# Gated and low modes through DRAM, an inverse DFT in each FFN tile, normalisation inside the groups, attention last

### What does this kernel compute?

```python
xn = _layernorm(x)                                   # x: (8, 4096, 1024)
# mixer s, on chunks of 64 tokens
Xh = rfft(xn in chunks of 64)                        # 33 modes for each chunk and feature
A_r, A_i = block_causal_attention(Xh[:4].real), block_causal_attention(Xh[:4].imag)
H_r, H_i = causal_conv(Xh[4:].real), causal_conv(Xh[4:].imag)   # depthwise 7 taps, gelu, 1024x1024
g = sigmoid(mean(chunk) @ gate_w.T)
A_high = complex(H_r * g, H_i * g) + Xh[4:]
A_low  = alpha * complex(A_r, A_i) + (1 - alpha) * Xh[:4]
s = irfft(concat(A_low, A_high), 64)
# FFN with block-quantised operands (blocks of 32, 3 bits)
h = gelu(q(xn) @ q(w_fc).T + b_fc)                   # 4096 hidden
g2 = silu(q(h) @ q(w_proj).T + b_proj)
out = x + s * g2
```

### Which lines change?

- The blocks of groups 1 to 3 are normalised and transformed inside the group before theirs; only the first 8 blocks come ahead of the groups. The mode buffers hold two groups.
- The gate is computed for each group. Attention and its output projection come after the four groups, before the FFN.
- The first-product weights are quantised in the groups, the second-product weights mostly beside attention, with ScalarE making the absolute values and VectorE bf16 maxima.
- The products of the groups, gated, go to DRAM (`hg_s`, bf16), and so do the low modes (`lo_s`). `load_hm` gathers 125 rows of them for one block, with six transfers, and `pe_irfft` is now one product per half with the matrix `Wv`. It runs inside the FFN, into the half of PSUM that the second product of that block had used. `s` is no longer stored.
- The final operations of a block read `s` from PSUM.

Cut to its core ("..." where lines are left out):

```diff
@@ sync
+    def load_hm(e, n):
+        k, a = n // 2, n % 2
+        if n >= 1:
+            e.wait_ge(t_y, n)
+        rows = Hm.ap()
+        e.dma_start(out=rows[0:58, :], in_=hg_s[k, 58 * a:58 * a + 58, 0:D]) \
+            .then_inc(hm_ld, 16)
...
         for i in range(NT):
             if i + 2 < NT:
                 load_x(e, 2 * i + 4)
             if i >= 1:
-                store_out(e, 2 * i - 2)
-                load_sx(e, 2 * i - 1)
-                store_out(e, 2 * i - 1)
-                load_sx(e, 2 * i)
+                n = 2 * i - 2
+                load_hm(e, n + 1)
+                store_out(e, n)
+                load_x2(e, n + 2)
+                load_hm(e, n + 2)
+                store_out(e, n + 1)
+                load_x2(e, n + 3)
             if i + 2 < NT:
                 load_x(e, 2 * i + 5)
@@ tensor
     def pe_irfft(e, n):
-        k, a = n // 2, n % 2
-        e.wait_ge(v_h, 2 * k + 2)
-        if n >= 1:
-            e.wait_ge(s_s2, n)
...
+        e.wait_ge(hm_ld, 96 * (n + 1))
+        if n < NSUB - 4:
+            e.wait_ge(v_u, n + 1)
+        elif n < NSUB - 2:
+            e.wait_ge(s_gelu, 16 * NT)
+        else:
+            e.wait_ge(v_vf, n - 1)
         for hf in range(2):
-            bk = bankB(2 + hf)
...
+            last = e.matmul(y_slot(n)[:, 512 * hf:512 * hf + 512], Wv.ap(),
+                            Hm.ap()[:, 512 * hf:512 * hf + 512], start=True, stop=True)
         last.then_inc(t_y, 1)

     def tensor_program(e):
         e.wait_ge(fp_ld, 16)
-        for n in range(NSUB):
+        for n in range(8):
             pe_dft(e, n)
         e.wait_ge(cst_ld, 16 * NCST)
+        for g in range(4):
+            for z in range(16):
+                pe_conv(e, g, z)
+                if z == 8 and g >= 1:
+                    pe_gate(e, g)
+                if z == 12:
+                    pe_wtr(e, 4 * g)
+            for q in range(4):
+                k = 4 * g + q
+                n = 8 * g + 8 + 2 * q
...
+                    pe_gbc(e, k)
+                    pe_pw(e, k, 0)
+                if g < 3:
+                    pe_dft(e, n)
...
         pe_qkv(e)
-        pe_gate(e)
...
         pe_oproj(e)
...
         pe_xtr(e, 1)
         pe_ffn(e)

     def pe_fc(e, i):
         e.wait_ge(s_xev, 2 * i + 2)
+        if i == 0:
+            e.wait_ge(s_lo, 4)
         for q in range(16):
...
+            if i >= 2 and q in (5, 11):
+                pe_irfft(e, 2 * i - 4 + q // 11)
...
     def pe_proj_chunk(e, i, c):
         if c == 0 and i >= 1:
-            e.wait_ge(v_u, 2 * i)
+            e.wait_ge(v_vf, 2 * i)
@@ vector
     def dve_t1(e, n):
-        e.wait_ge(sx_ld, 32 * (n + 1))
-        e.scalar_tensor_tensor(s_t.ap(), x2_t.ap(), rstd_t.ap()[:, n:n + 1], s_t.ap(),
+        e.wait_ge(t_y, n + 1)
+        e.wait_ge(x2_ld[n % 2], 16 * (n // 2 + 1))
+        e.scalar_tensor_tensor(y_slot(n), x2_t[n % 2].ap(), rstd_t.ap()[:, n:n + 1], y_slot(n),
                                op0=AluOpType.mult, op1=AluOpType.add)
+        e.drain()

     def dve_v(e, n):
-        e.scalar_tensor_tensor(s_t.ap(), s_t.ap(), nmr_t.ap()[:, n:n + 1], th_t.ap(),
-                               op0=AluOpType.add, op1=AluOpType.mult)
+        e.scalar_tensor_tensor(th_t.ap(), y_slot(n), nmr_t.ap()[:, n:n + 1], th_t.ap(),
+                               op0=AluOpType.add, op1=AluOpType.mult).then_inc(v_vf, 1)
         e.drain()

     def dve_o(e, n):
-        e.tensor_tensor(s_t.ap(), s_t.ap(), x2_t.ap(), op=AluOpType.add) \
+        e.tensor_tensor(x2_t[n % 2].ap(), x2_t[n % 2].ap(), th_t.ap(), op=AluOpType.add) \
             .then_inc(v_out, 1)

     def dve_ffn(e):
...
                 if i >= 1:
-                    n = 2 * i - 2
-                    if q == 0:
-                        dve_y(e, n)
-                        dve_y(e, n + 1)
-                    if q == 3:
-                        dve_u(e, n)
-                        dve_t1(e, n)
-                        e.drain()
-                    if q == 4:
-                        dve_v(e, n)
-                    if q == 5:
-                        dve_o(e, n)
-                    if q == 11:
-                        dve_u(e, n + 1)
-                        dve_t1(e, n + 1)
-                        e.drain()
-                    if q == 12:
-                        dve_v(e, n + 1)
-                    if q == 13:
-                        dve_o(e, n + 1)
+                    if q in (3, 9):
+                        dve_u(e, n + q // 9)
+                    if q in (6, 12):
+                        dve_t1(e, n + q // 12)
+                        dve_v(e, n + q // 12)
+                    if q in (6, 13):
+                        dve_o(e, n + q // 13)
@@ scalar (unchanged in the FFN's steps)
                 if i >= 1:      # now: 1 <= i < NT - 1
                     if q == 1:
                         act_th(e, 2 * i - 2)
                     if q == 8:
                         act_th(e, 2 * i - 1)
```

More of the change, by code:

```diff
@@ L51, in make_consts @@
     wi[32] = 0.0
[L52 to L68, removed]
+    Wv = np.zeros((128, 128), np.float32)
+    for h in range(2):
+        cols = slice(64 * h, 64 * h + 64)
+        Wv[29 * h:29 * h + 29, cols] = wr[4:33]
+        Wv[58 + 28 * h:58 + 28 * h + 28, cols] = wi[4:32]
+        Wv[114 + 4 * h:114 + 4 * h + 4, cols] = wr[0:4]
+        Wv[122 + 3 * h:122 + 3 * h + 3, cols] = wi[1:4]
+    Sel = np.zeros((65, 16 * 29), np.float32)
+    for ch in range(16):
+        Sel[ch, 29 * ch:29 * ch + 29] = 0.5
+        Sel[32 + ch, 29 * ch:29 * ch + 29] = 0.5
+    Sel[64] = 0.5
     cid = np.arange(128) // 4
@@ L141, in build_program @@
     ow_ld = sem("ow_ld")
-    pw_ld = sem("pw_ld")
+    pwr_ld = sem("pwr_ld")
+    pwi_ld = sem("pwi_ld")
+    hg_st = [sem("hg_st0"), sem("hg_st1")]
+    lo_st = sem("lo_st")
+    hm_ld = sem("hm_ld")
+    s_wab = sem("s_wab")
+    v_wab = sem("v_wab")
     v_gm = sem("v_gm")
@@ L225, in build_program @@
     acc_t = sb("acc_t", (128, 512), BF16, es_f)
+    Hm = sb("Hm", (128, D), BF16, es_f)
+    xa_t = sb("xa_t", (128, 1024), F32, es_f)
+    xqT_t = sb("xqT_t", (128, 8 * TT), BF16, es_f)
+    x2_t = [sb("x2_t%d" % k, (128, 1024), F32, es_f) for k in range(2)]
+    es_th = ExitStack()
+    th_t = sb("th_t", (128, 1024), F32, es_th)
+    es_th.close()
+    xi_t = sb("xi_t", (128, 1024), BF16, es_f)
     rsb_t = sb("rsb_t", (128, 256), BF16, es_f)
@@ new lines, in build_program @@
+    cp_i = []
+    for k in range(2):
+        cp_r.append(sb("cp_r%d" % k, (128, 8 * 16 * LR), BF16, esM))
+        cp_i.append(sb("cp_i%d" % k, (128, 8 * 16 * LI), BF16, esM))
+    dwdg = sb("dwdg", (128, 112 * 128), BF16, esM)
+    Hbr = sb("Hbr", (128, 8 * 16 * LR), BF16, esM)
+    Fp = sb("Fp_sb", (128, 128), BF16, esM)
+    es_pw = ExitStack()
+    pwr = sb("pwr_sb", (128, 8 * D), BF16, es_pw)
+    pwi = sb("pwi_sb", (128, 8 * D), BF16, es_pw)
+    es_pw.close()
+    QT = sb("QT", (128, 8 * 512), BF16, esM)
@@ new lines, in build_program @@
+    KT = sb("KT", (128, 2 * 512), BF16, esM)
+    V1 = sb("V1", (128, 16 * 65), BF16, esM)
+    Pex = sb("Pex", (128, 2 * 1536), BF16, esM)
+    PT = sb("PT", (128, 1536), BF16, esM)
+    Ob = sb("Ob", (128, 512), BF16, esM)
+    Lo = sb("Lo", (128, 4 * D), BF16, esM)
+    mx = sb("mx", (128, 16), F32, esM)
+    nb = sb("nb", (128, 16), F32, esM)
+    rc = sb("rc", (128, 8), F32, esM)
+    at_pad = sb("at_pad", (128, 464), F32, esM)
+    gow = sb("gow", (128, 8 * D), BF16, esM)
+    Hbi = sb("Hbi", (128, 8 * 16 * LR), BF16, esM)
@@ L321, in dft_slot, with y_slot @@
     def dft_slot(n):
-        ps = psA if n % 4 < 2 else psB
+        lo = 0 if n < 8 and n % 2 == 1 else 1024
+        return psB.ap()[:, lo:lo + 1024]
+    def y_slot(n):
+        ps = psA if n >= NSUB - 4 else psB
         return ps.ap()[:, 1024 * (n % 2):1024 * (n % 2) + 1024]
@@ L390, in sync_program @@
                 "u p x -> p u x")).then_inc(wf_ld[b], 16)
-        for n in range(POS_FC[15] + 1, NSEQ):
+            load_wu(e, b + 21)
+            store_wu(e, b + 19)
+        for n in range(23, NSEQ):
+            load_wu(e, n + 2)
             store_wu(e, n)
@@ L395, in sync_program @@
         load_x(e, 2)
-        e.wait_ge(wq_st[0], 16 * NSEQ // 2)
+        for mt in range(4):
+            e.wait_ge(s_lo, mt + 1)
+            e.dma_start(out=lo_s[mt], in_=Lo.ap()[:, D * mt:D * mt + D]).then_inc(lo_st, 16)
         e.wait_ge(wq_st[1], 16 * NSEQ // 2)
[L398 to L401, removed]
+        e.dma_start(out=bpj_t.ap(), in_=bpj_h).then_inc(b_ld, 16)
+        e.wait_ge(v_wfree, NSEQ)
+        load_x2(e, 0)
+        load_x2(e, 1)
+        for p in range(2):
+            e.wait_ge(hg_st[p], 16 * 8)
+        e.wait_ge(lo_st, 16 * 4)
+        e.wait_ge(t_fc, 1)
+        load_hm(e, 0)
         load_x(e, 3)
-        load_sx(e, 0)
         for i in range(NT):
@@ new lines, in pool_hg @@
+    def pool_hg(e, k):
+        e.wait_ge(v_h, 2 * k + 2)
```

(261 more changed lines are left out.)

498 lines of the change are left out of this document (206 added, 292 removed).

### What did one profiled run look like?

How to read it: one execution, slowest core, us unless ns; L and a number is a source line. 1 busy time by engine, 2 the same in 40 slices (tenths; PEclk the granted TensorE clock), 3 DMA queues, 4 the chain that set the end, 5 groups by cost and what they waited for, 6 DMA issues and landing times.

```text
span 1526.8 us, 24578 instructions; the slowest of 8 cores (1520.6 to 1526.8 us)
## 1 busy us (share of the span) xinstructions
PE 1321.8 (87%) x8667; PEld 842.2 (55%) x8672; DVE 1048.9 (69%) x1360; ACT 693.5 (45%) x1345; POOL 44.1 (3%) x79
## 2 busy tenths in 40 slices
PE   1238566999999947899999999999999999999967
PEld 1224333545454516757757756756756756766723
DVE  3466778986868413676686686686777677777664
ACT  3683437444444225635536535635635624634600
POOL 2120000000000000000000000000000000000000
PEclk9999557999999968899999999999999999999989
DMA  9979623564656558102122122122112123122113
GB/s 193 221 212 219 144 84 123 170 223 160 235 167 223 188 197 264 64 29 98 56 70 97 56 70 98 56 70 97 57 69 104 50 70 103 51 69 98 51 47 124
DMA packets 50168, 182.34 MB, mean 119 GB/s; under 512 B 5400, under 2 KB 7808, under 8 KB 45952
## 3 DMA queue, kind: packets, MB, share of 16 engines
q1 hardware_dynamic: 36048, 144.08, 28.5%
q0 software_dynamic: 14000, 36.70, 9.5%
HBM read 141.96 MB, written 50.33 MB: 126 GB/s over the span
## 4 chain that ended last, share of the span: by engine, by line
PE 76%; DMA 8%; ACT 6%; DVE 4%; issue 2%; DVEq 2%; SPq 1%; POOL 0%; ACTq 0%; POOLq 0%
PE psA L789 27%; PE psB L807 26%; PE psA L651 6%; DMA xt<-x 4%; PE psB L675 3%; PE psA L675 3%; DMA xa_t<-x 3%; PE psB L822 2%; PE psB L694 1%; PE psA L516 1%; ACT xnb_t L1203 1%; PE psA L773 1%; PE psB L690 1%; ACT dwdg L1383 1%; PE psB L575 1%
## 5 line engine op out<-in xcount | busy, mean ns | idle before, releaser
L789 PE MATMUL psA<-xqT_t,WfcT 128*128 128x256 bf16 x4096 | 456.1, 275 | 9.3 <-ACT xqT_t L1287 5.3
L789 PEld LDWEIGHTS psA<-xqT_t,WfcT 128*128 128x128 bf16 x4096 | 403.6, 99 | 62.4 <-issue 9.9
L807 PE MATMUL psB<-WpjT,hq_t 128*128 128x512 bf16 x1920 | 421.4, 379 | 0.0
L807 PEld LDWEIGHTS psB<-WpjT,hq_t 128*128 128x128 bf16 x1920 | 186.7, 98 | 216.7
L1297 ACT ACTIVATE h_t<-psA,bfc_t 128x256 f32<-128x256 f32 x512 | 215.1, 474 | 177.9 <-PE psA L789 171.9
L927 DVE TENSOR_TENSOR acc_t<-acc_t,ab_t 128x512 bf16<-128x512 bf16 x224 | 95.3, 425 | 137.9 <-ACT ab_t L1308 120.9
L949 DVE TENSOR_TENSOR hq_t<-h_t,rsb_t 128x2048 int16<-128x2048 f32 x64 | 146.5, 2289 | 39.3 <-PE psB L807 37.2
L1308 ACT ACTIVATE ab_t<-h_t 128x512 bf16<-128x512 f32 x256 | 160.6, 634 | 5.4 <-DVE acc_t L927 5.4
L1313 ACT ACTIVATE xa_t<-xa_t,nmr_t,rstd_t 128x1024 f32<-128x1024 f32 x32 | 39.6, 1238 | 184.4 <-DMA xa_t<-x 184.4
L881 DVE TENSOR_REDUCE wam<-wst 128x64 f32<-128x2048 f32 x32 | 94.4, 2949 | 0.5 <-issue 0.5
L953 DVE TENSOR_TENSOR hq_t<-hq_t,scb_t 128x2048 bf16<-128x2048 int16 x64 | 78.4, 1225 | 6.2 <-issue 0.4
(11 more groups left out here) (143 smaller groups left out, 1337.7 us busy)
## 6 DMA issues: line engine op xcount, KB each, us to landing
xt<-x SPq DMA_DIRECT2D x32, 512.0 KB, 5.1
wst<-wpjP SPq DMA_DIRECT2D x16, 1024.0 KB, 7.7
wst<-wfcP SPq DMA_DIRECT2D x16, 1024.0 KB, 7.5
s_s<-s_ring POOLq DMA_DIRECT2D x32, 512.0 KB, 4.5
xa_t<-x SPq DMA_DIRECT2D x32, 512.0 KB, 4.2
s_t<-s_s SPq DMA_DIRECT2D x31, 512.0 KB, 3.8
x_t<-x SPq DMA_DIRECT2D x31, 512.0 KB, 5.2
out<-s_t SPq DMA_DIRECT2D x31, 512.0 KB, 2.9
```

The lines of the kernel that those rows point to most:

```text
L789: last = e.matmul(psA.ap()[:, 512 * (q % 4) + TT * r: 512 * (q % 4) + TT * r + TT], WfcT.ap()[:, 1024 * t + 128 * s:1024 * t + 128 * s + 128],
L807: last = e.matmul(bankB(2 * a + nh), hq_t.ap()[:, TT * t + 128 * a:TT * t + 128 * a + 128], wp4[:, 8 * nh:8 * nh + 8, t, :], start=(t == 0 ...
```

### What were the times without the change?

| | |
|---|---|
| median, lowest, highest of 3 runs | 1530.8, 1528.99, 1694.94 us |
| profiled execution, its own time | 1528.43 us |
| its span; the cores' spans | 1526.8 us; 1520.6 to 1526.8 us |
| mean granted TensorE clock of the cores | 0.943 to 0.946 |
| busy, share of the span | PE 1321.8 us (87%), DVE 1048.9 (69%), ACT 693.5 (45%), POOL 44.1 (3%) |
| DMA | 182.34 MB, mean 119 GB/s |

### What was expected?

From 624 us on the kernel was taken as bound by TensorE. 1531 us, less 95 for the front, plus 196 for FFN stalls, gave about 1630, taken as 1622 for overlap; range 1545 to 1665 us.

### Did it help?

New time over old: 1.165, so slower.

The changed kernel takes 1787.23 us (median of 4 runs, 1773.21 to 1851.35) against 1529.99 us. The ratio is 1.165, 95% interval 1.1589 to 1.1711: slower by 16.5%. In two of these four executions cores of one die ran at a lower clock and took longer; the ratio leaves such executions out. The profiled execution took 1773.21 us, with a span of 1771.6 us; the spans of the eight cores are 1756.6 to 1771.6 us, and their mean granted clock, 0.943 to 0.946 before, is 0.863 to 0.870.

The account below looks back on a forecast made before the run.

Parts of the forecast that it names:

- its cause in the FFN: FFN: the change puts TensorE behind VectorE; 14 us per tile for 14 tiles, +196 us.
- part of the delays might overlap: Whole kernel: the sum of about 1630 us was lowered to 1622 because some delays may coincide.
- the first wait: FFN, first product, step 5: the inverse DFT waits for `dve_u`, 3.3 us of stall per tile.
- the second and third waits: FFN: step 11 waits for `dve_u`, 6.8 us with the tanh delay; the second product waits about 2 us for `dve_v`.
- the missing term: the clock: FFN: 14 us per tile counted stalls and 1.7 us of new matmuls, with no term for a lower clock.
- Front: All ahead of the second tile's first product: about -95 us, so that tile starts near 530 us.
- normalisation ahead of all: Start of the kernel: 121.8 us alone before; now only 8 of 32 blocks, some 45 us, stand alone.
- I keep their length: Groups, 263 to about 550 us: 76 us of inverse DFT leaves, transforms, gates and waits enter; length unchanged.
- The passage: From attention to the FFN: the WfcT load moves under attention, making it some 30 us shorter.
- Attention: Attention stage: gains VectorE work, about 10 us.
- The strongest way to the other side: Whole kernel: front saves 150 us, stalls stay at 118 us, about 1499 us; faster by over 2% given 0.07.

### Why the prediction failed in size, though its cause in the FFN was right

**The main cause of the measured outcome** is that TensorE, which had run the FFN of the kernel before without a gap, is made to wait three times in each of 14 tiles for VectorE (11.56 us), and then runs slower for a few microseconds each time because the granted clock has fallen (5.05 us); the two added products take 2.02 us. A tile grows from 56.46 to 75.10 us, 261 us in all. With the same products placed two steps later in TensorE's order, and nothing else touched, 172 of the 252 us that the change costs were gone (1609.7 us).

The forecast growth was 91 us (1622 less 1531), and the traces show 244.8. Two steps of the prediction failed: it put the slower matmuls behind each wait at nothing (71 us), and it kept the length of the groups, which grew by 57 us or more (most of the 79 us by which the front was missed). Another 10 us had been taken off its sum because part of the delays might overlap; none did. The waits and products came out 6 us cheaper than forecast.

- *FFN, the first wait.* The prediction said that the inverse-DFT product at step 5 waits 3.3 us for VectorE's operation, since that stands behind the running maximum of step 3, and that behind the gelu of step 4. Right: 3.35 us. It could be read from the timeline of before alone, by comparing when the operation ended (750.8) with when TensorE would come there (747.4).
- *FFN, the second and third waits.* Predicted 6.8 and about 2 us, measured 6.18 and 2.03 us. The reason given for the second, that ScalarE's tanh waits for VectorE's last operation on the first block and holds the gelus behind it, showed as 2.80 us of idle ScalarE ahead of the tanh. With the tanh moved one step later the wait was 4.95 us and the kernel about 19 us faster, known to some 9 us. The Trainium skill, "TensorE: Matmul & The Clock Gate", "Architectural detail: the array is 16× 32×32, not 1× 128×128", says that ScalarE and VectorE take their queues strictly in order; by that rule a blocked tanh blocks the gelus behind it, as the trace shows.
- *FFN, the missing term: the clock.* "With 1.7 us of new matmuls this is 14 us per tile" took the matmuls behind a wait at full speed. The granted clock stood at 0.50 for the 3.2 us behind the first wait, 0.72 behind the second and 0.56 behind the third: 5.05 us a tile, 14 tiles, 71 us. In the kernel before, with one wait of 3.36 us added to a tile and no other change, the tile grew by 5.19 us and the kernel by 75 us to 1604.4: 1.83 of the 5.19 us are slower matmuls. The new products are slowed as well: 2.02 us a tile for the predicted 1.7, and each took 1.01 us where it took 0.46 to 0.59 at full clock. The warning was on the page of before, whose clock row is below full at the stretches with waits and not in the FFN. The Trainium skill, "TensorE: Matmul & The Clock Gate", "HAM oscillation — how this bites in real kernels", describes a kernel in which a wait for a DMA in every tile throttles TensorE anew in every tile; by that rule the cost comes with each tile, as it does here.
- *Front: sized at 95 us, measured 15.9 us.* This step failed by 79 us. The front is what lies ahead of the second tile's first product. By stages (us):

| stage | before | changed | forecast change | measured change |
|---|---|---|---|---|
| normalisation ahead of all | 121.8 | 37.8 | -77 | -84.0 |
| groups: before to their last product at 573.9, changed to the first Q product at 405.9 | 310.7 | 368.1 | 0 | +57.4 |
| attention and output projection, up to the next stage | 141.4 | 155.9 | +10 | +14.5 |
| passage to the second tile | 50.2 | 46.4 | -30 | -3.8 |

Together that is 15.9 us less, where about 95 less were forecast.

- *The groups.* "I keep their length" is what failed: normalisation and groups together were to end near 332 us, but the Q product behind them starts at 405.9 us. The transforms and gates share half of PSUM with each other, and ScalarE's copy out of it stood behind a normalisation that waits for VectorE, which has a third of a weight slab ahead of it: 58 us of waits in nine of the sixteen steps `q` of the groups. With ScalarE's two operations swapped the last group began 40.0 us sooner and the kernel took 1736.4 us. Of the rest, 19.6 us is the wait for the gate's weights, which the first group now needs at once, and 8.5 us a wait for VectorE ahead of the Q product; these two were read from the trace and not tried.
- *The passage.* It was to be 30 us shorter. The prediction let the groups of the kernel before end at about 550 us, but TensorE was at their last products until 573.9 us. Counted from there the passage became 3.8 us shorter; counted from 550 us it is 28 us shorter, and the groups are 81 us longer. Either way the two together are 54 us longer, for the 30 us shorter that was forecast.
- *Attention.* 10 us more were forecast and 14.5 measured. TensorE's eight waits there for VectorE's attention output (`Ob`) went from 20.9 to 41.0 us in sum; that VectorE's quantising causes this was not tried.
- *The strongest way to the other side*, a front shorter by 150 us with stalls at their floor of 118 us, was far off on both terms: 15.9 and 261 us.

What is left open: why, with the two products moved to steps 7 and 13, the waits that remain leave the clock at 1.00 in some tiles (61.8 us) and at 0.61 behind the wait in others (63.4 us) is not explained by these runs.

### What carries over to other kernels?

When work is put into an engine that has had no gap, find the exact place in its order, and then the moment at which its operand is ready on the other engine's present timeline; if that is later, the difference is paid in every iteration, and on TensorE the slower matmuls behind it come on top (here about half as much again: 1.83 us for 3.36, 5.05 for 11.56). A wait may be long because a third engine, in order, stands between the two: follow the chain through it. A stage that overlaps another is only as short as the shared buffer lets it be, so list who frees each half of PSUM and what stands ahead of that instruction.

### What did the runs show of the hardware that was not expected?

- Behind a wait of 3.35 us in the middle of dense matmuls the granted clock stood at 0.50 for 3.2 us, though the stretches before it (26.3 us, nearly all second product, and 8.7 us of first product) had run at 1.00. In the kernel before with the one wait added, it stood at 0.62 for 3.3 us behind 3.36 us. Behind 2.03 us ahead of the second product, in a tile with two earlier waits, it stood at 0.56 for 3.9 us. With at most 1.40 us there and one earlier wait of at most 2.7 us, the first half of the second product took 13.97 us, near its 13.81 at full clock.
- One wait of 3.36 us cost a tile 5.19 us: 61.65 us from one to the next in most tiles, and up to 62.9 in the others.
- The six gathers for a block (rows of 2 KB from DRAM), begun at 1206.5 for the product at 1225.4, were in no tile of the loop what the product waited for: TensorE's waits there name VectorE alone. Only once, behind the loop, did a product wait for them, 3.3 us.
